# A three-layer masked attention and graph kernel on eight cores: the graph layer's x and n transposed whole into one bank, and its four instruction lists written in another order

## The chip, the cores and the metric

The kernel runs on the eight cores of one Trainium2 chip. Each core takes 16 of the 128 graphs and works alone: nothing is exchanged between cores. The time is that of the slowest core, in microseconds (us) of device time. A profile shows one execution on its slowest core: TensorE (PE, with its weight loads as PEld), VectorE (DVE), ScalarE (ACT), GpSimd (POOL) and SyncE (SP), which only issues transfers.

## What is computed

Input x holds 128 graphs of 128 nodes with 256 features each, all in float32; adj is their 0/1 adjacency. Three layers of masked attention (4 heads of 64) come first, then a graph layer with 8 heads of 32. Each layer's result is added to its input and normalised over the features. In the attention layers the mask keeps the neighbours. The graph layer, cut to what matters:

```python
sm = score_mask[:, None, :, :]; keep = ~sm[..., 0:1]
m = embs @ map_w.T + map_b
sem = m.reshape(b, s, h, dk).transpose(0, 2, 1, 3)
n = sem / jnp.maximum(norm(sem), COS_EPS)
cos_adj = ((n @ n.T) * ~sm) > THRESHOLD
q, k = m @ q_w.T + q_b, m @ k_w.T + k_b          # by heads
p_attn = softmax(where(sm, NEG, q @ k.T / sqrt(dk))) * keep
adj = cos_adj * p_attn
Ax = adj @ (embs @ gcn_map_w.T + gcn_map_b)       # by heads
out = relu((Ax @ gcn_W.T) / (adj.sum(-1) + 1))
x = layernorm(x + out)
```

## The kernel before

A core's 16 graphs are eight units of two graphs: unit u has the pair of a step t and a stream s (t = u // 2, s = u % 2). An attention iteration `it` handles both streams of one step; there are 12 (three layers of four steps), the last of them is `LAST` (11). The graph layer then goes unit by unit, u = 0 to 7; iteration numbers from `ATTN_ITS` (12) on name its layer norms.

Each engine has one instruction queue, worked through in order, and waits on semaphores at the head of each function. In the graph layer the order is written out by hand, as one list of calls per engine in a function `graph_layer()`: POOL L460 on, TensorE L993 on, ScalarE L1355 on, VectorE L1856 on. Nothing reorders them: an instruction that waits holds up all that stand behind it on its engine.

The first part of each list mixes the end of the attention layers with the start of the graph layer (the entry). The steps in it:

- Attention, iteration LAST: `scores` (TensorE), `maxima` (VectorE: mask added, row maxima), `exps` (ScalarE, four heads of one graph), `normalise` (VectorE takes the reciprocals, then multiplies graph 1; POOL multiplies graph 0), `transpose_probs` (TensorE) into two banks, `pt0` and `pt1` (VectorE and ScalarE copy one bank each), `weighted_values` (TensorE), `ot_hi` and `ot_lo` (ScalarE and VectorE split the result in two float32r parts), `project_out` (TensorE), `residual` and `statistics` (VectorE), `rstd_of` (ScalarE), `norm_rows` (POOL).
- Graph unit u: `graph_transpose_x` (TensorE), `graph_xt_hi` and `graph_xt_lo` (ScalarE, VectorE), `graph_map_value` for two graphs (TensorE) and `map_value_rows` (VectorE), `graph_project_q` and `_k` with their evictions `graph_q` and `graph_k` on ScalarE. For n: `squares` (POOL), `head_squares` (VectorE), `inverse_norms` (ScalarE), `normalised` (POOL), `transpose_n` (TensorE), `graph_n` (ScalarE).
- A job (u, half) is four heads: `job` (TensorE, 32 products for scores and cosines), `job_maxima`, `graph_exps` (ScalarE), `row_fold` (POOL, in three halvings) and `row_sums` (VectorE), `job_gates` (VectorE), `transpose_gates` (TensorE), `gates_both` (ScalarE). Then `gated_values`, `out_copy`, `transpose_out`, `output_scale`, `output_rows`, `output_sum`, and the norm.

PSUM has eight banks. Banks 4 to 7 hold a job's scores; the other four are `WORK = (2, 3, 0, 1)`: q and map_value(u, 0) use WORK[0], k and map_value(u, 1) use WORK[1], the gates use WORK[2] and WORK[3], the transposed output WORK[3]. A transpose of 128x128 is made as two halves of 64 rows of the input, each into its own bank (`transpose_half`, L553). Graph x goes so into banks 2 and 3, n into banks 0 and 1.

`keep_busy_first` and `keep_busy` (L973, L977) issue products of the identity with itself, whose result nobody reads: five in all, near the end of TensorE's list.

Of the kernel before, what the change touches and what calls it, by code (L numbers as in the profile page):

```python
# [33 lines left out]
def build(nc, x, adj, attn_w, attn_bo, gcn_w, gcn_cols, gcn_map_rows, gcn_tail, out):  # L34
# [16 lines left out]
    with ExitStack() as ctx:  # L51
# [288 lines left out]
        def _(pool):  # L340
# [117 lines left out]
            def graph_layer():  # L458
# [19 lines left out]
                norm_rows(LAST, 0)  # L478
# [4 lines left out]
                norm_rows(LAST, 1)  # L483
# [4 lines left out]
                norm_rows(ATTN_ITS, 0)  # L488
# [3 lines left out]
                output_sum(2)  # L492
                squares(5)
                row_fold(3, 1)
                normalised(5)
                row_fold(4, 0)
                row_fold(4, 1)
                squares(6)
                norm_rows(ATTN_ITS, 1)
                output_sum(3)  # L500
                normalised(6)
                row_fold(5, 0)
                row_fold(5, 1)
                norm_rows(ATTN_ITS + 1, 0)
# [17 lines left out]
        def _(pe):  # L522
# [257 lines left out]
            def graph_transpose_x(u):  # L780
# [55 lines left out]
            def transpose_n(u):  # L836
# [153 lines left out]
            def graph_layer():  # L990
# [100 lines left out]
                transpose_n(7)  # L1091
                transpose_gates(6, 0)
# [6 lines left out]
                keep_busy_first(2)  # L1099
                keep_busy(3)  # L1100
# [11 lines left out]
        def _(act):  # L1112
# [125 lines left out]
            def graph_xt_hi(u):  # L1238
# [4 lines left out]
                if u > 1:  # L1243
                    act.wait_ge(g_k_psum, u - 1)
                act.activation(halves(xt[s][HI].rearrange("p c n -> p (c n)")),
                               psum[:, bank:bank + 2, 0:GB * P].rearrange("p a (g i) -> p a g i", i=HP), ACT.Copy) \
                   .then_inc(g_xt_hi_ready, 1)
# [891 lines left out]
```

## Time and profile before

| | us |
|---|---|
| median of 3 runs | 353.37 (352.67 to 376.28) |
| the profiled execution | 352.7 |
| its span on the slowest core | 350.9 (cores: 348.4 to 350.9) |

| engine | busy us | share of the span |
|---|---|---|
| TensorE | 322.7 | 92% |
| VectorE | 269.9 | 77% |
| ScalarE | 250.5 | 71% |
| POOL | 173.0 | 49% |

The attention layers take the span's first 207 us and keep TensorE nearly full. The graph layer with its entry takes the rest. In the chain of work that ended last, TensorE has 72% of the span, VectorE 14%, ScalarE 7%. The granted clock of TensorE is given as a share of 2.4 GHz: 1.00 is that, 0.50 is 1.2 GHz. Idle time of an engine matters only where another waits for what it will do next; so the rows of the section below are mostly those in which an engine sat idle, with what ended the wait.

### The profile page before, as it was taken

The page shows a single profiled execution, that of the slowest core. Times are in us where ns is not written, and L with a number is a line of the kernel's source. Part 1 is how long each engine was busy: PE and PEld are TensorE (multiplying, and loading weights), DVE is VectorE, ACT ScalarE, POOL GpSimd, SP SyncE. Part 2 cuts the span into 40 slices and gives each one's busy share as a digit, 9 for nine tenths or more (in the row PEclk, how much of TensorE's full clock was granted, in tenths as well). Part 3 has the DMA queues.
Part 4 walks back from the last instruction along what each step waited for, and adds up shares of the span by engine and source line. Part 5 has one row for each costly group of instructions (what it writes and reads, how often), then busy time and mean ns, then how long its engine had stood idle before and what let it go on. Part 6 is the DMA issues. An engine that isn't in the chain of part 4 may idle for free.

```text
span 350.9 us, 10536 instructions; the slowest of 8 cores (348.4 to 350.9 us)
## 1 busy us (share of the span) xinstructions
PE 322.7 (92%) x3778; PEld 285.2 (81%) x3778; DVE 269.9 (77%) x1315; ACT 250.5 (71%) x804; POOL 173.0 (49%) x256
## 2 busy tenths in 40 slices
PE   7999999999999999999999998687989889998683
PEld 6879898989899998989989997676768767777562
DVE  2555888868688888676768758655898999899786
ACT  2486968687777777786777847552769688788863
POOL 0133354555555454444414334551866857778872
PEclk9999999999999999999999999989999999999956
DMA  6840000004000000060000000000000000001012
GB/s 161 243 123 2 2 2 1 3 3 115 22 2 2 4 0 2 2 168 17 2 2 3 0 2 3 1 3 0 4 1 2 2 34 2 3 32 36 29 34 90
DMA packets 11988, 10.13 MB, mean 29 GB/s; under 512 B 2976, under 2 KB 11936, under 8 KB 11936
## 3 DMA queue, kind: packets, MB, share of 16 engines
q1 hardware_dynamic: 11936, 9.46, 9.5%
q8 instruction: 30, 0.49, 0.6%
q14 instruction: 22, 0.18, 0.2%
HBM read 7.36 MB, written 2.10 MB: 27 GB/s over the span
## 4 chain that ended last, share of the span: by engine, by line
PE 72%; DVE 14%; ACT 7%; POOL 2%; issue 2%; DMA 2%; SPq 0%; DVEq 0%
PE psum L532 44%; PE psum L556 8%; PE psum L682 7%; PE psum L645 6%; ACT probs_all L1297 3%; DVE gated_all L1723 3%; DVE probs_all L1709 3%; PE psum L874 3%; DMA raw_w<-in_attn_w 2%; DVE map_value L1684 1%; PE psum L704 1%; ACT kt L1267 1%; ACT probs_t_all L1303 1%; PE psum L968 1%; POOL probs_all L364 1%
## 5 line engine op out<-in xcount | busy, mean ns | idle before, releaser
L1166 ACT ACTIVATE probs_all<-probs_all,neg_max 128x128 f32<-128x128 f32 x192 | 74.4, 391 | 7.5 <-DVE neg_max L1543 7.5
L385 POOL TENSOR_SCALAR x_rows<-y_sum,neg_mean,rstd 128x256 f32<-128x256 f32 x62 | 34.2, 561 | 47.2 <-ACT rstd L1191 43.5
L364 POOL TENSOR_TENSOR probs_all<-probs_all,rcp 128x512 f32<-128x512 f32 x24 | 25.0, 1042 | 57.5 <-DVE rcp L1553 57.4
L1297 ACT ACTIVATE probs_all<-probs_all,neg_max 128x128 f32<-128x128 f32 x120 | 39.2, 393 | 13.0 <-DVE neg_max L1709 12.8
L1543 DVE CUSTOM_DVE_ANT_0 probs_all<-psum,attn_mask 128x128 f32<-128x128 f32 x192 | 41.5, 285 | 1.3 <-PE psum L645 1.3
L373 POOL TENSOR_TENSOR x_keep<-x_rows,bias_rows 128x512 f32<-128x512 f32 x24 | 31.4, 1309 | 21.8 <-DVE y_sum L1577 21.8
L1166 ACT ACTIVATION_READ_ACCUMULATOR probs_all<-probs_all,neg_max 128x1 f32 x192 | 36.5, 190 | 0.0
L1160 ACT ACTIVATE v_rows<-psum 128x512 f32<-128x512 f32 x24 | 14.3, 597 | 27.5 <-PE psum L532 27.5
L1531 DVE TENSOR_TENSOR xt_lo<-psum,xt_hi 128x512 fp32r<-128x512 f32 x24 | 15.7, 687 | 21.2 <-ACT xt_hi L1119 21.2
L1709 DVE CUSTOM_DVE_ANT_0 probs_all<-psum,graph_mask 128x128 f32<-128x128 f32 x120 | 27.9, 285 | 4.3 <-PE psum L874 4.3
L1723 DVE SCALAR_TENSOR_TENSOR gated_all<-psum,probs_all 128x128 f32<-128x128 f32 x120 | 28.5, 286 | 1.6 <-ACT probs_all L1297 1.1
L645 PE MATMUL psum<-kt,qt 64*128 64x128 f32 x384 | 27.1, 280 | 0.0
L1553 DVE RECIPROCAL rcp<-row_sum 128x4 f32<-128x4 f32 x48 | 8.1, 172 | 24.4 <-ACT probs_all L1166 24.4
L682 PE MATMUL psum<-probs_t_all,v_rows 128*64 128x128 f32 x384 | 24.3, 281 | 0.0
L532 PE MATMUL psum<-xt_hi,g_hi 128*128 128x256 f32 (+1 forms) x96 | 24.1, 333 | 0.0
L1583 DVE BATCH_NORM_STATS2 bn<-y_sum 128x6 f32<-128x256 f32 x62 | 23.2, 417 | 0.7
L645 PEld LDWEIGHTS psum<-kt,qt 64*128 64x128 f32 x384 | 23.4, 188 | 0.1
L1556 DVE TENSOR_TENSOR probs_all<-probs_all,rcp 128x512 f32<-128x512 f32 x24 | 22.8, 950 | 0.8
L532 PE MATMUL psum<-xt_hi,w_hi 128*128 128x512 f32 (+1 forms) x72 | 21.9, 385 | 1.1 <-DVE xt_lo L1531 0.5
L532 PE MATMUL psum<-xt_lo,g_hi 128*128 128x256 f32 (+1 forms) x96 | 22.9, 319 | 0.0
L532 PE MATMUL psum<-xt_hi,g_lo 128*128 128x256 f32 (+1 forms) x96 | 22.8, 319 | 0.0
L682 PEld LDWEIGHTS psum<-probs_t_all,v_rows 128*64 128x64 f32 x384 | 21.4, 140 | 1.6 <-issue 0.2
(147 smaller groups left out, 937.4 us busy)
## 6 DMA issues: line engine op xcount, KB each, us to landing
x_rows<-in_x SPq DMA_DIRECT2D x8, 256.0 KB, 5.4
raw_w<-in_attn_w SPq DMA_DIRECT2D x2, 1024.0 KB, 7.5
out<-x_rows SPq DMA_DIRECT2D x7, 256.0 KB, 2.3
raw_w<-in_attn_w SPq DMA_DIRECT2D x4, 256.0 KB, 6.7
raw_w<-in_gcn_w SPq DMA_DIRECT2D x1, 1024.0 KB, 7.4
bias_rows<-in_attn_bo SPq DMA_DIRECT2D x3, 128.0 KB, 3.8
mask_words<-in_adj SPq DMA_DIRECT2D x8, 32.0 KB, 5.3
raw_g<-in_gcn_w SPq DMA_DIRECT2D x1, 256.0 KB, 7.3
```

The source lines that it names most:

```text
L364: pool.tensor_tensor(probs[s][:, 0], probs[s][:, 0], rcp[s][:, 0:H].unsqueeze(2).to_broadcast([P, H, N]), ALU.mult).then_inc(probs_ready[0 ...
L373: pool.tensor_tensor(x_keep[s][:].rearrange("p (b f) -> p b f", b=GB), x_rows[:, it % NT, s], bias_rows[:].unsqueeze(1).to_broadcast([P, G ...
L385: last = pool.tensor_scalar(x_rows[:, it % NT, s, b], y_sum[s][:, b * D:(b + 1) * D], neg_mean[s][:, b:b + 1], rstd[s][:, b:b + 1], ALU.ad ...
L532: last = pe.matmul(dst, left[a](c), right[b](c), start=(k == 0), stop=(k == n - 1))
L556: return pe.transpose(psum[:, bank + a, o * HP:(o + 1) * HP], rows[half], ident[half, half])
L645: last = pe.matmul(psum[:, score_bank(it, s) + r, o:o + N], qt[s][rows, c, b * N:(b + 1) * N], kt[s][rows, c, b * N:(b + 1) * N], start=Tr ...
L682: last = pe.matmul(psum[r * DH:(r + 1) * DH, WV_BANK[s], o:o + N], v_rows[it % 2][s][:, v:v + DH], probs_t[s][:, r, c * GB + b, :], start= ...
L1166: last = act.activation(probs[s][:, b, h, :], probs[s][:, b, h, :], ACT.Exp, scale=-1.0, bias=neg_max[s][:, b * H + h:b * H + h + 1], accu ...
L1297: act.activation(job_probs[half][:, b, r], job_probs[half][:, b, r], ACT.Exp, scale=-1.0, bias=neg_max[half][:, b * 4 + r:b * 4 + r + 1]). ...
L1543: last = dve.tensor_tensor_reduce(probs[s][:, r, h, :], psum[:, score_bank(it, s) + r, h * N:(h + 1) * N], attn_mask[:, it % NT, s, h % GB ...
L1709: dve.tensor_tensor_reduce(job_probs[half][:, b, r], SCORE[:, r, b * N:(b + 1) * N], graph_mask[:, t, s, b], 1.0, FAR, ALU.add, ALU.min, n ...
L1723: last = dve.scalar_tensor_tensor(gated[half][:, b, r], SCORE[:, r, o:o + N], THRESHOLD, job_probs[half][:, b, r], ALU.is_gt, ALU.mult, ac ...
```

## The change

Two things change, both in the graph layer. First, the transposes of x (from unit 2 on) and of n (all units) are made whole, four of 128x128 in one bank in place of eight halves in two, and the evictions read one bank straight. The waits of all functions stay as they are. The gates and the attention layers keep their halves.

```diff
+            def transpose_full(bank, o, rows):
+                return pe.transpose(psum[:, bank, o * N:(o + 1) * N], rows, ident[:])
...
             def graph_transpose_x(u):
...
-                        for a in range(2):
-                            last = transpose_half(4 if u == 1 else 2, c * GB + b, x_rows[:, t, s, b, c * P:(c + 1) * P], a)
+                        rows = x_rows[:, t, s, b, c * P:(c + 1) * P]
+                        if u > 1:
+                            last = transpose_full(WORK[0], c * GB + b, rows)
+                        else:
+                            for a in range(2):
+                                last = transpose_half(4 if u == 1 else 2, c * GB + b, rows, a)
...
             def transpose_n(u):
...
-                        for a in range(2):
-                            last = transpose_half(WORK[2], c * GB + b, n_rows[s][:, b, c * P:(c + 1) * P], a)
+                        last = transpose_full(WORK[2], c * GB + b, n_rows[s][:, b, c * P:(c + 1) * P])
...
             def graph_xt_hi(u):
...
+                if u > 1:
+                    act.activation(hi, psum[:, WORK[0], :], ACT.Copy).then_inc(g_xt_hi_ready, 1)
...
             def graph_n(u):
...
-                act.activation(halves(flat_m[u % 2]),
-                               psum[:, BACK, 0:GB * P].rearrange("p a (g i) -> p a g i", i=HP), ACT.Copy) \
-                   .then_inc(g_n_ready, 1)
+                act.activation(flat_m[u % 2], psum[:, WORK[2], :], ACT.Copy).then_inc(g_n_ready, 1)
...
             def graph_xt_lo(u):
...
+                if u > 1:
+                    dve.tensor_tensor(lo, psum[:, WORK[0], :], hi, ALU.subtract).then_inc(g_xt_lo_ready, 1)
```

Second, the four lists hold the same calls in another order. On TensorE only two things move:

```diff
                 transpose_probs(LAST, 0)
-                job(0, 0)
                 weighted_values(LAST, 1)
                 weighted_values(LAST, 0)
+                job(0, 0)
...
                 transpose_n(7)
+                keep_busy_first(2)
+                keep_busy(3)
...
                 transpose_gates(7, 0)
-                keep_busy_first(2)
-                keep_busy(3)
                 transpose_last_gates(0)
```

On the other three most moves are in the entry. Further moves that the prediction speaks of, first on POOL:

```diff
+                row_fold(0, 0)
+                norm_rows(LAST, 0)
                 squares(1)
+                norm_rows(LAST, 1)
                 normalised(1)
-                row_fold(0, 0)
```

On ScalarE:

```diff
-                graph_exps(1, 0, 3)
                 graph_q(2)
                 graph_k(2)
+                graph_exps(1, 0, 3)
...
+                graph_q(7)
                 inverse_norms(7)
-                graph_q(7)
```

On VectorE:

```diff
+                row_sums(1, 1)
+                output_scale(1)
                 job_maxima(2, 0, 0)
                 job_maxima(2, 0, 1)
-                row_sums(1, 1)
                 graph_xt_lo(4)
...
-                output_scale(1)
-                output_rows(1)
                 map_value_rows(4, 1)
+                output_rows(1)
...
+                statistics(ATTN_ITS + 2, 0)
                 job_maxima(7, 0, 0)
```

VectorE's queue in the entry before, from the last row maxima of the attention (ahead of the first row here) to the copies of the transposed probabilities. ot_lo is `ot_lo`, rcp and the probs_all row after it are `normalise`, y_sum is `residual`, bn and mean_var are `statistics`:

```order
L1684 TENSOR_TENSOR map_value<-psum,row_bias 128x512 x2
L1568 TENSOR_TENSOR ot_lo<-psum,ot_hi 128x512 x2
L1553 RECIPROCAL rcp<-row_sum 128x4 x2
L1556 TENSOR_TENSOR probs_all<-probs_all,rcp 128x512
L1693 TENSOR_REDUCE head_sq<-square 128x16
L1577 TENSOR_TENSOR y_sum<-psum,x_keep 128x512 x2
L1553 RECIPROCAL rcp<-row_sum 128x4 x2
L1556 TENSOR_TENSOR probs_all<-probs_all,rcp 128x512
L1583 BN_STATS bn<-y_sum 128x6 x2
L1587 BN_AGGR mean_var<-bn 128x2 x2
L1583 BN_STATS bn<-y_sum 128x6 x2
L1587 BN_AGGR mean_var<-bn 128x2 x2
```

And the same stretch of the change:

```order
L1561 RECIPROCAL rcp<-row_sum 128x4
L1576 TENSOR_TENSOR ot_lo<-psum,ot_hi 128x512
L1694 TENSOR_TENSOR map_value<-psum,row_bias 128x512
L1576 TENSOR_TENSOR ot_lo<-psum,ot_hi 128x512
L1694 TENSOR_TENSOR map_value<-psum,row_bias 128x512
```

Then come the row maxima of `maxima(LAST, 0, 1)`, and behind them:

```order
L1561 RECIPROCAL rcp<-row_sum 128x4
L1585 TENSOR_TENSOR y_sum<-psum,x_keep 128x512
L1703 TENSOR_REDUCE head_sq<-square 128x16
L1591 BN_STATS bn<-y_sum 128x6 x2
L1595 BN_AGGR mean_var<-bn 128x2 x2
L1585 TENSOR_TENSOR y_sum<-psum,x_keep 128x512
L1561 RECIPROCAL rcp<-row_sum 128x4
L1564 TENSOR_TENSOR probs_all<-probs_all,rcp 128x512
L1561 RECIPROCAL rcp<-row_sum 128x4
L1564 TENSOR_TENSOR probs_all<-probs_all,rcp 128x512
L1591 BN_STATS bn<-y_sum 128x6 x2
L1595 BN_AGGR mean_var<-bn 128x2 x2
```

The first ot_lo moves ahead of both map_value rows, one of the four sets of maxima moves behind them, a residual stands before head_sq, and the two multiplies of probs_all come as a pair, next to last before the statistics and the copies.

ScalarE's queue in the entry before, from the copies of the transposed probabilities of LAST-1. probs_all, row_sum is `exps`, ot_hi is `ot_hi`, log_sq and inv_norm are `inverse_norms`, log_var and rstd are `rstd_of`:

```order
L1166 ACTIVATE probs_all,row_sum<-probs_all,neg_max 128x128 x4
L1182 ACTIVATE ot_hi<-psum 128x512
L1166 ACTIVATE probs_all,row_sum<-probs_all,neg_max 128x128 x4
L1182 ACTIVATE ot_hi<-psum 128x512
L1166 ACTIVATE probs_all,row_sum<-probs_all,neg_max 128x128 x4
L1277 ACTIVATE log_sq<-head_sq,floor_col 128x16
L1279 ACTIVATE inv_norm<-log_sq 128x16
L1166 ACTIVATE probs_all,row_sum<-probs_all,neg_max 128x128 x4
L1258 ACTIVATE qt<-psum,fused_b 128x256 x2
L1267 ACTIVATE kt<-psum,fused_b 128x256 x2
L1284 ACTIVATE m_rows<-psum 128x2x4x64
L1174 ACTIVATE probs_t_all<-psum 128x8x64 x2
```

And in the change:

```order
L1173 ACTIVATE probs_all,row_sum<-probs_all,neg_max 128x128 x4
L1189 ACTIVATE ot_hi<-psum 128x512 x2
L1173 ACTIVATE probs_all,row_sum<-probs_all,neg_max 128x128 x8
L1287 ACTIVATE log_sq<-head_sq,floor_col 128x16
L1289 ACTIVATE inv_norm<-log_sq 128x16
L1173 ACTIVATE probs_all,row_sum<-probs_all,neg_max 128x128 x4
L1195 ACTIVATE log_var<-mean_var,eps_col 128x2
L1198 ACTIVATE rstd<-log_var 128x2
L1268 ACTIVATE qt<-psum,fused_b 128x256 x2
L1294 ACTIVATE m_rows<-psum 128x512
L1181 ACTIVATE probs_t_all<-psum 128x8x64
L1195 ACTIVATE log_var<-mean_var,eps_col 128x2
```

Both ot_hi follow the first set of exponentials, and one set of exponentials now stands behind log_sq and inv_norm, which wait for head_sq. A log_var and rstd stand before qt and another between m_rows and the last copy of the probabilities.

TensorE's queue in the tail, of the change, from the last n transposes (the rows with ident alone are the idle products):

```order
L560 MATMUL psum<-ident,n_rows 128x128 x4
L975 MATMUL psum<-ident 128x128 x5
L556 MATMUL psum<-ident,gated_all 128x64 x16
L881 MATMUL psum<-kt,qt 128x128 x8
L881 MATMUL psum<-m_rows 128x128 x8
L556 MATMUL psum<-ident,gated_all 128x64 x16
L910 MATMUL psum<-probs_t_all,map_value 32x128 x16
L881 MATMUL psum<-kt,qt 128x128 x8
L881 MATMUL psum<-m_rows 128x128 x8
L920 MATMUL psum<-ident,out_t 128x128 x4
L556 MATMUL psum<-ident,gated_all 128x64 x16
L556 MATMUL psum<-ident,probs_all 128x64 x16
```

Before, those idle products stood between the gated_all row and the probs_all row that end this list.

## Rows read from the trace of the kernel before

**Rows 1.** Windows: us; busy us (instructions) per engine, granted clock, DMA; 207 to 328.

```profile
207.00:245.00 38.00, 30.48 (x347) 27.46 (x347) 25.10 (x102) 20.88 (x72) 13.81 (x20) 0.96 0.01 2
...
277.00:328.00 51.00, 45.52 (x720) 37.68 (x720) 48.37 (x334) 43.92 (x121) 38.03 (x56) 1.00 0.07 23
```

**Rows 2.** Chain that ended last, entry: start us, us, what.

```profile
216.04 0.69 DVE map_value L1684
...
219.13 1.46 POOL square L416
...
222.66 1.04 POOL probs_all L364
...
224.58 1.20 POOL n_rows L443 x2
```

**Rows 3.** TensorE timeline, entry: start us, us, instructions, idle before and releaser.

```profile
211.05 1.97 PE L682 MATMUL psum<-probs_t_all,v_rows 128*64 128x128 f32 x32
...
217.38 0.50 PE L532 MATMUL psum<-w_hi,ot_hi 128*128 128x256 f32 x2 [1.38 <-DVE ot_lo L1568]
...
225.92 0.46 PE L556 MATMUL psum<-ident,n_rows 64*128 64x64 f32 x8 [2.58 <-POOL n_rows L443]
...
229.79 2.68 PE L682 MATMUL psum<-probs_t_all,v_rows 128*64 128x128 f32 x32
233.90 0.50 PE L532 MATMUL psum<-w_hi,ot_hi 128*128 128x256 f32 x2 [1.43 <-DVE ot_lo L1568]
...
237.97 0.70 PE L532 MATMUL psum<-g_hi,xt_hi 128*128 128x512 f32 x2 [0.95 <-DVE y_sum L1577]
...
244.76 0.46 PE L556 MATMUL psum<-ident,x_rows 64*128 64x64 f32 x8 [0.93 <-ACT kt L1267]
245.15 0.73 PE L874 MATMUL psum<-kt,qt 32*128 32x128 f32 x16
```

**Rows 4.** Windows, as rows 1: the clock after the wait and in the tail.

```profile
228.00:230.00 2.00, 2.00 (x34) 1.77 (x36) 0.57 (x1) 1.28 (x5) 0.97 (x2) 0.50 0.03 8
...
334.00:344.00 10.00, 8.87 (x102) 7.74 (x106) 8.71 (x53) 6.01 (x24) 6.56 (x10) 0.50 0.09 29
```

**Rows 5.** TensorE timeline: four whole transposes and what follows them.

```profile
259.58 0.65 PE L913 MATMUL psum<-ident,out_t 128*128 128x128 f32 x4
259.99 0.71 PE L532 MATMUL psum<-g_hi,xt_hi 128*128 128x512 f32 x2
```

**Rows 6.** Lines, 240 to 351 us: group, forms, count, busy us, mean ns, idle.

```profile
L427 POOL TENSOR_TENSOR fold<-probs_all 128x512 f32<-128x512 f32 x15 | 19.2, 1280 | 5.1 <-ACT probs_all L1297 4.9
...
L1693 DVE TENSOR_REDUCE head_sq<-square 128x16 f32<-128x512 f32 x7 | 4.8, 680 | 1.2 <-POOL square L416 1.2
...
L1338 ACT ACTIVATE out_t<-psum 128x512 f32<-128x512 f32 x7 | 4.1, 587 | 0.1
L1284 ACT ACTIVATE m_rows<-psum 128x512 f32<-128x512 f32 x7 | 4.1, 582 | 1.4 <-PE psum L556 1.4
```

**Rows 7.** VectorE timeline, entry: the two multiplies of the probabilities.

```profile
218.10 1.57 DVE L1556 TENSOR_TENSOR probs_all<-probs_all,rcp 128x512 f32<-128x512 f32 x1
...
223.68 0.69 DVE L1556 TENSOR_TENSOR probs_all<-probs_all,rcp 128x512 f32<-128x512 f32 x1
```

**Rows 8.** TensorE timeline, middle.

```profile
257.30 0.46 PE L556 MATMUL psum<-ident,x_rows 64*128 64x64 f32 x8 [0.48 <-ACT kt L1267]
...
270.90 0.73 PE L532 MATMUL psum<-g_hi,xt_hi 128*128 128x512 f32 x2 [0.25 <-DVE xt_lo L1674]
...
276.59 0.47 PE L556 MATMUL psum<-ident,n_rows 64*128 64x64 f32 x8 [0.85 <-DVE scaled L1755]
```

**Rows 9.** TensorE timeline, tail.

```profile
327.93 0.71 PE L556 MATMUL psum<-ident,gated_all 64*128 64x64 f32 x16 [1.30 <-ACT m_rows L1284]
...
339.18 2.50 PE L968 MATMUL psum<-ident 128*128 128x128 f32 x10
```

**Rows 10.** ScalarE timeline, tail: the copy that the last gates wait for.

```profile
339.90 1.00 ACT L1303 ACTIVATE probs_t_all<-psum 128x1024 f32<-128x1024 f32 x1
```

More of the change, by code:

```diff
@@ L482, in graph_layer @@
                 row_fold(1, 1)
-                norm_rows(LAST, 1)
+                norm_rows(ATTN_ITS, 0)
                 normalised(3)
@@ L492, in graph_layer @@
                 output_sum(2)
+                norm_rows(ATTN_ITS, 1)
                 squares(5)
@@ L502, in graph_layer @@
                 row_fold(5, 0)
+                output_sum(4)
                 row_fold(5, 1)
-                norm_rows(ATTN_ITS + 1, 0)
                 squares(7)
@@ L1355, in graph_layer @@
             def graph_layer():
+                rstd_of(LAST - 2, 0)
+                rstd_of(LAST - 2, 1)
                 v_out(LAST, 1)
@@ L1383, in graph_layer @@
                 graph_exps(0, 0, 3)
+                rstd_of(LAST, 0)
                 graph_q(1)
+                rstd_of(LAST, 1)
                 graph_k(1)
@@ L1389, in graph_layer @@
                 graph_exps(0, 1, 1)
[L1390 removed]
                 graph_exps(0, 1, 2)
+                graph_exps(0, 1, 3)
                 graph_n(1)
[L1393 removed]
                 gates_both(0, 0)
@@ L1418, in graph_layer @@
                 graph_exps(2, 0, 2)
-                rstd_of(ATTN_ITS, 0)
-                inverse_norms(3)
                 graph_exps(2, 0, 3)
@@ L1437, in graph_layer @@
                 inverse_norms(4)
+                rstd_of(ATTN_ITS, 1)
                 out_copy(2)
@@ L1455, in graph_layer @@
                 graph_exps(4, 1, 0)
-                rstd_of(ATTN_ITS, 1)
                 rstd_of(ATTN_ITS + 1, 0)
@@ L1469, in graph_layer @@
                 graph_k(6)
+                inverse_norms(6)
                 out_copy(4)
                 graph_xt_hi(7)
-                inverse_norms(6)
+                rstd_of(ATTN_ITS + 1, 1)
                 graph_exps(5, 1, 0)
@@ L1478, in graph_layer @@
                 gates_both(5, 0)
-                rstd_of(ATTN_ITS + 1, 1)
                 graph_exps(6, 0, 0)
@@ L1494, in graph_layer @@
                 gates_both(6, 0)
+                rstd_of(ATTN_ITS + 2, 0)
                 graph_exps(7, 0, 0)
@@ L1500, in graph_layer @@
                 out_copy(6)
-                rstd_of(ATTN_ITS + 2, 0)
                 last_exps(0, 0)
@@ L1886, in graph_layer @@
                 job_gates(0, 0, 0)
+                residual(LAST, 0)
                 job_gates(0, 0, 1)
@@ L1889, in graph_layer @@
                 job_gates(0, 0, 3)
-                residual(LAST, 0)
-                residual(LAST, 1)
                 statistics(LAST, 0)
                 map_value_rows(1, 0)
+                row_sums(0, 0)
+                residual(LAST, 1)
                 map_value_rows(1, 1)
+                statistics(LAST, 1)
                 head_squares(1)
@@ L1927, in graph_layer @@
                 map_value_rows(3, 1)
-                statistics(LAST, 1)
                 job_gates(1, 1, 1)
@@ L2005, in graph_layer @@
                 map_value_rows(6, 0)
+                map_value_rows(6, 1)
                 job_maxima(5, 0, 0)
+                row_sums(4, 0)
                 job_maxima(5, 0, 1)
-                map_value_rows(6, 1)
                 job_maxima(5, 0, 2)
@@ L2015, in graph_layer @@
                 job_gates(5, 0, 3)
-                row_sums(4, 0)
                 row_sums(4, 1)
+                statistics(ATTN_ITS + 1, 1)
                 output_scale(4)
@@ L2028, in graph_layer @@
                 job_gates(5, 1, 3)
-                statistics(ATTN_ITS + 1, 1)
                 map_value_rows(7, 0)
+                map_value_rows(7, 1)
                 row_sums(5, 0)
                 job_maxima(6, 0, 0)
-                map_value_rows(7, 1)
                 job_maxima(6, 0, 1)
@@ L2062, in graph_layer @@
                 job_gates(7, 0, 3)
-                statistics(ATTN_ITS + 2, 0)
                 output_scale(6)
```

88 lines of the change are left out of this document (41 added, 47 removed).

## The prediction

> **What bounds the kernel now.** I read the views in this order: busy time by stretch, the chain of work that ended last, TensorE's timeline with its idle times, then the timelines of ScalarE, VectorE and GpSimd at the places where TensorE waits. Three parts of the graph layer differ. The entry (207 to 245 us) holds TensorE 30.5 us of 38 and VectorE 25.1: no engine is full, so the time goes into waits [rows 1]. From 277 to 328 us VectorE is busy 48.4 us of 51 and is the bound [rows 1]. The tail is a chain at half clock.
>
> In the entry the chain runs from the second map_value (ends 216.73) through POOL's square, which only starts at 219.13 because POOL's normalise stands before it, and through a second normalise on POOL (222.66) to n_rows, ending at 225.8 [rows 2]. TensorE waits for this: idle 1.38 us before project_out, 2.58 before the n transposes, 1.43 before the second project_out, 0.95 before map_value(1,0); together 6.34 us [rows 3]. After the 2.58 us wait the granted clock of TensorE was 0.50 in 228 to 230 us, which is 1.2 of its 2.4 GHz [rows 4]. The 32 products of weighted_values took 2.68 us there and 1.97 at the full clock just before [rows 3].
>
> **Part by part.**
>
> *Whole transposes.* Eight half transposes take 0.39 us from the start of the first to the start of what follows (244.76 to 245.15) [rows 3]. Four whole 128x128 transposes of out_t take 0.41 (259.58 to 259.99) [rows 5]. There are 14 changed places (six x, eight n), so 14 x 0.02 = 0.3 us of TensorE time, most of it in waits. The eviction by ScalarE is the same size: m_rows from two banks 582 ns, out_t from one bank 587 ns [rows 6]; xt_hi and xt_lo keep their 128x512 elements too. No wait in the code is relaxed by the bank that comes free, so I take 0; bounds -0.3 to +0.3.
>
> The Trainium skill, "TensorE: Matmul & The Clock Gate", Part 3: Packing small matmuls, says that matmuls in different row groups run concurrently, by which two halves cost about one and a whole transpose, with twice the columns, would cost about twice as much. By that rule the four would take 0.78 us instead of 0.39 and the sum below would lose 14 x 0.39 = 5.5 us; the trace's own whole transposes do not agree.
>
> *Entry, first wait (1.38 us).* VectorE now does ot_lo(LAST-1,0) before map_value_rows(0,0), no longer behind both map_value_rows and the last set of maxima. ot_hi no longer waits behind a set of exps. So project_out's operand is ready at about 214.9, before TensorE is done with map_value (216.0). I count 1.38 gained.
>
> *Entry, second wait (2.58 us).* square starts when POOL is free and map_value is there, 216.8, not 219.13: maxima(LAST,0,1) and the recip for POOL's normalise no longer stand ahead. With 1.04 us for 128x512 on POOL [rows 2], 0.68 for head_sq [rows 6] and 0.6 for a residual before it, and about 2.0 for Ln, Exp, norm_cap and n_rows (1.20 of it in [rows 2]), n_rows is ready at 221.3 to 221.8. TensorE was done with q and k at 225.92 - 2.58 = 223.34 [rows 3] and will be at 223.34 - 1.38 = 221.96. So the whole 2.58 goes, and what is late next is TensorE's own queue.
>
> *Entry, price of the new order.* exps(LAST,0,1) now run behind inverse_norms(0), which needs head_sq: by the estimate above from 219.7 to 221.2, where before they were the second of the four sets. The VectorE multiply normalise(LAST,0,1) moves behind normalise(LAST,1,1) and ends near 223.1. Behind it wait transpose_probs(LAST,0) on TensorE, statistics(LAST-1,1) and both pt0 on VectorE, rstd_of and pt1(LAST,0) on ScalarE, and so weighted_values. I walk it, with 0.6 to 0.7 us for each transposition, copy and multiply, 1.0 for statistics and 1.9 for weighted_values: probabilities transposed 224.0, pt0 pair done 225.6, weighted_values done 226.6, ot_lo(LAST,0) done 228.0 to 228.4 against 233.90 before: 5.5 to 5.9 us. The new waits inside (about 0.1, 0.8 and 0.9 us, less an old 0.25) cost some 1.5. The multiply on VectorE took 1.57 us while POOL was at its own normalise and 0.69 when POOL had just ended [rows 7]; two more such meetings would cost up to 1.8.
>
> *Entry, rest.* job(0,0) is put behind weighted_values, so ot_hi and ot_lo of LAST start earlier and job is hidden by them. residual(LAST,0) comes after two gates instead of eight, so y_sum is there when the second project_out ends: the 0.95 wait goes. The 1.43 wait is covered by job. Without the 2.58 us of idle time the clock should stay up: worth 0.7 us on weighted_values [rows 3], and, as an estimate, about as much on the job before it at the same clock (32 products at 0.50), with the transposes some 1.6. Sum: 6.34 + 1.6 - 1.0 (new waits, of which part lies under the 1.43 already counted) = 7.0. By the walk: 5.7 + 0.95 + 0.3 = 7.0 at x(2)'s transposition, 244.76 before [rows 3]. Bounds: 4.0 if the clock falls all the same and both meetings on the port happen, 8.0 with no new wait.
>
> *Middle (245 to 277).* exps(1,0,3) go behind q(2) and k(2), which frees the 0.48 us wait for kt; statistics(LAST,1), row_sums(0,0), row_fold(0,0) and two norm_rows lie in the entry now, where VectorE and POOL were idle, so xt_lo(4) is earlier (0.25), and output_scale(1) before job_maxima(2,0,0) makes scaled(1) ready for the n transposes (0.85) [rows 8]. Sum 1.6, bounds 0 and 2.0. The cover of output_scale(1) is VectorE's idle time before that job; row_sums(1,1) there waits for POOL's row_fold(1,1), which I place at 267.1 where the job's scores come at 268.6. If that cover is gone, each microsecond of lateness is a microsecond of the chain.
>
> *277 to 328.* The same work on the full engine in nearly the same order [rows 1]; 2.6 us idle in all. I take 0, bounds -1.5 to +1.
>
> *Tail.* The five idle products took 2.50 us at half clock, right before the last transposes [rows 9]. They now lie in the 1.30 us wait for m_rows [rows 9], where ten records at full clock fit (1.25). The last gates then wait for ScalarE's copy, which ends at 339.90 + 1.00 = 340.9 [rows 10], against 339.18 + 2.50 = 341.68: 0.7 gained. statistics(ATTN_ITS+2,0) and graph_q(7) leave the queue before job 7: 0.5, and up to 1.0 if job(7,1), just after 334, runs at the full clock. Against it the last few products and transposes may stay at 0.50, the clock of 334 to 344 us [rows 4], 0.3 longer. Sum 1.0, bounds -0.5 and 2.0.
>
> **Sum.** 7.0 + 1.6 + 0 + 1.0 = 9.6 us. The profiled execution took 352.7 us (span 350.9), 0.7 below the runs' median of 353.37. 352.7 - 9.6 = 343.1, and 343.8 as a median.
>
> **The rivals.**
>
> *Half is given back (347 to 350 us).* The entry brings only 4 to 5 us because the exps and the multiplies on the port come late, the clock still falls, and the middle brings nothing: 353.4 - 4.5 = 348.9. For it: many small new waits in one queue each; VectorE's 1.57 us multiply. Against: the walk leaves every removed wait more than 0.3 us of slack. Chance 0.22.
>
> *Packing decides.* Whole transposes cost twice the halves: 343.8 + 5.5 = 349.3 us. For it: the halves do sit in two row groups. Against: out_t's whole transposes at 0.41 us [rows 5]. The page of the Trainium skill named above would have it so. Chance 0.03.
>
> *The redrawn lists do nothing (353 us).* The waits belong to something else, such as POOL's own length. Against: POOL is idle 24 us of 38 in the entry [rows 1]. Chance 0.03.
>
> *Slower (360 us).* Row sums now stand ahead of the next maxima at six places, and a row sum needs the last of POOL's three folds. The first takes 1.28 us [rows 6]; with the two of half and a quarter of the size I count 2.6. If VectorE waits out a whole fold at all six: 343.8 + 6 x 2.6 = 359.4. It is slower than before from 1.6 us of wait per place. For it: POOL gets norm_rows put ahead of folds at unit 4. Against: most of these folds end over 1 us ahead. Chance 0.04.
>
> **How the numbers follow.** Forecast as in the sum 0.68. About 2% is what a measurement tells from no change, so the bound of faster is 346.3 us. Of the forecast's own range (340.5 to 347) nearly all is below it, and a little of the first rival: faster 0.70, same 0.25, slower 0.05. The low end has all three parts near their upper bounds (8.0 + 2.0 + 2.0 = 12, less a little); the high end takes in the half-given-back case: 340.5 to 350.
>
> **What would show it.** Right: TensorE's idle time before the n transposes of unit 0 under 0.5 us, no 0.50 clock at that point, x(2)'s transposition near 237.8 us, the four whole transposes at 0.4 us, VectorE over 90% in the 51 us before the tail, idle products outside the last 12 us. Wrong: row_sum waiting for fold on VectorE, log_sq holding ScalarE while exps wait, or a later entry with the same waits under other names.

## The result and the profile after

The changed kernel takes 342.86 us (median of 4 runs, 342.44 to 343.59); its ratio to the kernel before is 0.971 [0.968, 0.975], so it is 2.9% faster, 10.1 us of 353. The forecast was 343.8. On eight cores some executions have cores at a clearly lower granted clock and take longer: times and ratios here are of the others, and a kernel's mean core span is taken over all its cores, of all runs, whose granted clock was above 0.96. The profiled execution has a span of 341.8 us on core 3 (cores: 338.9 to 341.8).

The two profiles are of different cores, and graph x(0) and x(1) are transposed at 207.39 us before and at 208.75 after. Counted from there:

| from the start of x(0) to | before | after | gained in the stretch | forecast |
|---|---|---|---|---|
| the transposes of x(2) (end of the entry) | 37.37 | 29.89 | 7.5 | 7.0 |
| the transposes of n(3) (end of the middle) | 69.20 | 59.78 | 1.9 | 1.6 |
| the transposes of n(7) | 118.78 | 108.70 | 0.7 | 0 |
| the end of the span | 143.5 | 133.05 | 0.4 | 1.0 |

These are the slowest cores. In the changed kernel x(2) comes 29.85 to 29.89 us from x(0) on all eight cores; before, it came at 35.76 on core 2 and at 36.83 to 37.37 on the other seven, so the entry's gain is 5.9 to 7.5 us, by core. From the transposes of n(7) to the end of the span it is 24.2 us before (mean of eight cores, 23.1 to 25.3) and 24.1 after (23.8 to 24.4): averaged over the cores the tail gave nothing.

TensorE's timeline after, in the entry (start us, us, instructions, idle before and its releaser), answers to [rows 3]:

```profile
217.20 0.41 PE L532 MATMUL psum<-w_hi,ot_hi 128*128 128x256 f32 x2
...
222.96 0.60 PE L560 MATMUL psum<-ident,n_rows 128*128 128x128 f32 x4
223.49 1.57 PE L556 MATMUL psum<-ident,probs_all 64*128 64x64 f32 x32
225.35 1.97 PE L686 MATMUL psum<-probs_t_all,v_rows 128*64 128x128 f32 x32 [0.29 <-DVE probs_t_all L1570]
227.25 0.73 PE L881 MATMUL psum<-kt,qt 32*128 32x128 f32 x16
227.80 0.62 PE L881 MATMUL psum<-m_rows 32*128 32x128 f32 x16
228.74 0.51 PE L532 MATMUL psum<-w_hi,ot_hi 128*128 128x256 f32 x2 [0.32 <-DVE ot_lo L1576]
...
231.80 0.70 PE L532 MATMUL psum<-g_hi,xt_hi 128*128 128x512 f32 x2
...
238.64 0.66 PE L560 MATMUL psum<-ident,x_rows 128*128 128x128 f32 x4 [0.93 <-ACT kt L1277]
239.23 0.73 PE L881 MATMUL psum<-kt,qt 32*128 32x128 f32 x16
```

The waits of 1.38, 2.58 and 0.95 us are gone, the one of 1.43 is 0.32, and weighted_values takes 1.97 us in place of 2.68. The wait for kt of 0.93 stands as it was.

Windows after (us; busy us and instructions of PE, PEld, DVE, ACT, POOL; granted clock; DMA) answer to [rows 1, 4]:

```profile
207.00:238.00 31.00, 29.95 (x348) 27.33 (x346) 25.44 (x107) 21.69 (x75) 18.08 (x28) 1.00 0.01 2
228.00:230.00 2.00, 1.68 (x26) 1.49 (x21) 1.83 (x12) 0.98 (x3) 0.65 (x1) 1.00 0.01 4
...
270.00:319.00 49.00, 45.65 (x692) 38.34 (x690) 47.36 (x322) 43.02 (x119) 36.03 (x51) 1.00 0.06 19
323.00:330.00 7.00, 4.93 (x84) 3.90 (x84) 6.34 (x41) 4.46 (x19) 5.13 (x7) 0.76 0.12 40
330.00:336.00 6.00, 3.67 (x52) 2.88 (x52) 5.30 (x31) 4.24 (x15) 2.37 (x6) 0.72 0.01 3
```

In the entry TensorE is busy 29.95 us of 31, where it was 30.48 of 38: it is now the bound there. At 228 to 230 the clock is 1.00. From 270 to 319 VectorE is busy 97% (95% before), still the bound. In the tail the clock is 0.72 to 0.76.

TensorE's timeline after, middle and tail, answers to [rows 8, 9]:

```profile
250.66 0.66 PE L560 MATMUL psum<-ident,x_rows 128*128 128x128 f32 x4
...
264.00 0.73 PE L532 MATMUL psum<-g_hi,xt_hi 128*128 128x512 f32 x2 [0.40 <-DVE xt_lo L1684]
...
268.53 0.66 PE L560 MATMUL psum<-ident,n_rows 128*128 128x128 f32 x4
...
317.95 1.28 PE L975 MATMUL psum<-ident 128*128 128x128 f32 x10
319.16 0.71 PE L556 MATMUL psum<-ident,gated_all 64*128 64x64 f32 x16
...
325.24 1.24 PE L881 MATMUL psum<-kt,qt 32*128 32x128 f32 x16 [1.05 <-DVE gated_all L1733]
326.25 1.08 PE L881 MATMUL psum<-m_rows 32*128 32x128 f32 x16
...
332.07 1.12 PE L556 MATMUL psum<-ident,probs_all 64*128 64x64 f32 x16 [2.21 <-ACT probs_t_all L1311]
333.33 1.94 PE L944 MATMUL psum<-probs_t_all,map_value 128*32 128x128 f32 x32
```

The waits for kt (0.48) and scaled (0.85) in the middle are gone; the one for xt_lo(4) is 0.40 in place of 0.25. The idle products fill the old wait of 1.30 us, but job(7,1), the last transposes and the last products run at half clock. The last transposes do so on all eight cores (1.07 to 1.12 us), job(7,1) throughout on four.

### The profile page after: what moved, and what is told of

Its sections match the earlier page's. It is cut to its first block, busy times and chain, and to the rows that moved or that the text cites. A ratio compares the mean times of both kernels' runs of the same rounds, so it can differ in the third digit from the quotient of the medians.

```text
span 341.8 us, 10424 instructions; the slowest of 8 cores (338.9 to 341.8 us)
## 1 busy us (share of the span) xinstructions
PE 321.1 (94%) x3722; PEld 285.8 (84%) x3722; DVE 269.0 (79%) x1315; ACT 250.9 (73%) x804; POOL 172.6 (50%) x256
## 4 chain that ended last, share of the span: by engine, by line
PE 68%; POOL 12%; ACT 6%; DVE 6%; issue 5%; DMA 1%; POOLq 0%; DVEq 0%
PE psum L532 44%; PE psum L556 6%; PE psum L686 6%; PE psum L649 6%; POOL fold L427 4%; POOL fold L431 3%; POOL y_sum L454 1%; POOL n_rows L443 1%; PE psum L881 1%; ACT probs_all L1305 1%; DMA x_rows<-in_x 1%; PE psum L708 1%; ACT probs_all L1173 1%; ACT probs_all L1317 1%; POOL square L416 1%
## 5 line engine op out<-in xcount | busy, mean ns | idle before, releaser
L1305 ACT ACTIVATE probs_all<-probs_all,neg_max 128x128 f32<-128x128 f32 x120 | 39.2, 393 | 10.3 <-DVE neg_max L1719 10.1
L427 POOL TENSOR_TENSOR fold<-probs_all 128x512 f32<-128x512 f32 x15 | 19.2, 1282 | 13.6 <-ACT probs_all L1305 13.6
L532 PE MATMUL psum<-xt_hi,g_hi 128*128 128x256 f32 (+1 forms) x96 | 24.2, 333 | 0.0
L686 PE MATMUL psum<-probs_t_all,v_rows 128*64 128x128 f32 x384 | 23.6, 276 | 0.3 <-DVE probs_t_all L1570 0.3
L1591 DVE BATCH_NORM_STATS2 bn<-y_sum 128x6 f32<-128x256 f32 x62 | 23.2, 417 | 0.7
L649 PEld LDWEIGHTS psum<-kt,qt 64*128 64x128 f32 x384 | 23.4, 188 | 0.1
L532 PE MATMUL psum<-xt_hi,g_lo 128*128 128x256 f32 (+1 forms) x96 | 22.9, 320 | 0.0
L532 PE MATMUL psum<-xt_lo,g_hi 128*128 128x256 f32 (+1 forms) x96 | 22.9, 319 | 0.0
```

Source lines behind the costliest of these rows:

```text
L427: pool.tensor_tensor(fold[:, half], p[:, :, 0:n], p[:, :, n:N], ALU.add).then_inc(fold_step, 1)
L532: last = pe.matmul(dst, left[a](c), right[b](c), start=(k == 0), stop=(k == n - 1))
L649: last = pe.matmul(psum[:, score_bank(it, s) + r, o:o + N], qt[s][rows, c, b * N:(b + 1) * N], kt[s][rows, c, b * N:(b + 1) * N], start=Tr ...
L686: last = pe.matmul(psum[r * DH:(r + 1) * DH, WV_BANK[s], o:o + N], v_rows[it % 2][s][:, v:v + DH], probs_t[s][:, r, c * GB + b, :], start= ...
L1305: act.activation(job_probs[half][:, b, r], job_probs[half][:, b, r], ACT.Exp, scale=-1.0, bias=neg_max[half][:, b * 4 + r:b * 4 + r + 1]). ...
```

## The experiments

Each ratio is to the kernel before on the same chip; one thousandth of it is 0.35 us.

### Which of the two edits brings the time

The new lists with the old halves, and the old lists with whole transposes.

> The new lists with the half transposes of before. My theory: the lists bring all of the gain, so this is within 0.5 us of the changed kernel, 342.5 to 343.5. Rival (the new lists need the whole transposes or the rival on packing): halves would be 3 to 5 us faster than the changed kernel, or 2 us and more slower if the single bank matters.

> The four lists of before with the whole transposes of x and n. My theory (four whole transposes take the place of eight halves in the same time, 0.41 us against 0.39, and no wait is relaxed): within 0.5 us of the kernel before, about 353. Rival (packing decides: a whole transpose costs twice its two halves, 0.39 us more at each of 14 places): up to 5.5 us slower, 356 to 359, and four x transposes 0.8 us from start to what follows.

Measured: lists alone 342.72 us, 0.971 [0.968, 0.974]; transposes alone 353.52 us, 1.003 [1.001, 1.005]. So the lists bring all. In the old lists the whole transposes cost little: 0.2 to 1.7 us by the ratio, nothing in the mean core span (349.7 us with and without), and 0.45 us in the trace, where n(7) comes 119.23 us from x(0) against 118.78. In the new lists nothing can be seen. TensorE's timeline with whole transposes in the old lists shows two kinds of place:

```profile
245.30 0.66 PE L560 MATMUL psum<-ident,x_rows 128*128 128x128 f32 x4 [0.93 <-ACT kt L1277]
245.88 0.73 PE L881 MATMUL psum<-kt,qt 32*128 32x128 f32 x16
...
248.86 0.60 PE L560 MATMUL psum<-ident,n_rows 128*128 128x128 f32 x4
249.22 0.71 PE L532 MATMUL psum<-g_hi,xt_hi 128*128 128x512 f32 x2
```

Start to start, four whole transposes take 0.58 us where a job's products follow and 0.36 where the split products (128x512) do; halves take 0.39 in both places (244.76 to 245.15 in [rows 3], and 248.23 to 248.62 before). A row of out_t with its 0.41 [rows 5] was of the second kind only. There is a third kind, once: at n(0), where the transposes of the probabilities follow, halves take 0.28 us (225.92 to 226.20 before) and whole ones 0.56 (226.35 to 226.91 in this run). Whether what follows makes the difference, or which rows are transposed, was not tried.

### Entry or rest

Whole transposes in both; the lists new up to the transposes of x(2) and old behind them, and the other way round.

> Whole transposes, the new lists up to the transposition of x(2), the old ones behind it. My theory: the entry carries 7.0 us by my sum (7.5 by the two traces), so 345.5 to 346.5. Rival (entry gain needs the later lists, half is given back): 348 to 350.

> Whole transposes, the old lists up to the transposition of x(2), the new ones behind it; what the new lists had moved into the entry stands where it stood. My theory: about 1.5 to 3 us are left for the middle and the tail, 350.5 to 352. Rival (the middle's gain came only from the work moved into the entry): 353 or more.

Measured: entry 345.61 us, 0.980 [0.977, 0.982]; rest 350.99 us, 0.995 [0.993, 0.997]. That is 7.2 and 1.7 us, 8.9 together, of 10.1: some 1.2 us come only with both. x(2) starts 29.89 us from x(0) with the new entry, as in the changed kernel, and 37.40 with the new rest. The 1.2 us lie in the middle: from x(2) to the transposes of n(3) it is 31.83 us before, 31.97 with the new entry alone, 31.25 with the new rest alone and 29.89 with both. With the new rest alone the folds and norm_rows that had moved into the entry are back in POOL's list, and TensorE waits for POOL at n(2):

```profile
263.89 0.63 PE L560 MATMUL psum<-ident,n_rows 128*128 128x128 f32 x4 [0.97 <-POOL n_rows L443]
```

### VectorE's order at the first wait

```diff
+maxima(LAST, 0, 1)
+map_value_rows(0, 0)
+map_value_rows(0, 1)
 normalise(LAST, 0, 0)
 ot_lo(LAST - 1, 0)
-map_value_rows(0, 0)
 ot_lo(LAST - 1, 1)
-map_value_rows(0, 1)
-maxima(LAST, 0, 1)
```

> The changed kernel with one move of VectorE's entry undone: maxima(LAST,0,1) and both map_value_rows stand ahead of both ot_lo's again. My step says that this move took the 1.38 us wait of TensorE before project_out: then that wait comes back, 1.2 to 1.6 us before the first project_out, x(2) starts 1.2 to 1.6 us later from x(0), and the ratio is 0.975 (1.3 to 1.5 us more than the changed kernel's 0.9714). Rival 1: ScalarE's exps did it (ot_hi no longer behind a set): no wait comes back, 0.9714. Rival 2: square on POOL, which now reads map_value early, gives part of it back: the wait is 1.4 us but the n transposes get no wait of their own, x(2) only 0.7 us later.

Measured: 344.65 us, 0.976 [0.974, 0.978], 1.7 us slower than the changed kernel. On TensorE:

```profile
218.34 0.51 PE L532 MATMUL psum<-w_hi,ot_hi 128*128 128x256 f32 x2 [1.44 <-DVE ot_lo L1576]
```

The wait is back and x(2) comes 1.6 us later from x(0), at 31.51: this move took the first wait, not ScalarE's exps, and nothing behind gave it back.

### The job's place

```diff
 transpose_probs(LAST, 0)
+job(0, 0)
 weighted_values(LAST, 1)
 weighted_values(LAST, 0)
-job(0, 0)
```

> The changed kernel with job(0,0) ahead of weighted_values again. Theory (job waits for kt on ScalarE, which is now behind both copies of the probabilities, and weighted_values and all behind it wait with it): kt is there at 226.5 in the trace, 1.2 us after weighted_values could start, plus 1.15 us for the job, so 2 to 2.7 us slower, 345 to 346. Rival (the move of the job was without effect): 343.

Measured: 345.37 us, 0.980 [0.979, 0.982], 3.0 us slower. TensorE's timeline on the slowest core:

```profile
224.84 1.24 PE L881 MATMUL psum<-kt,qt 32*128 32x128 f32 x16 [1.76 <-ACT kt L1277]
...
226.87 2.64 PE L686 MATMUL psum<-probs_t_all,v_rows 128*64 128x128 f32 x32
...
230.93 0.51 PE L532 MATMUL psum<-w_hi,ot_hi 128*128 128x256 f32 x2 [1.43 <-DVE ot_lo L1576]
```

Ahead of weighted_values the job meets a wait of 1.76 us for kt, which ScalarE's new order evicts behind the copies of the probabilities; TensorE falls to half clock (1.24 and 2.64 us for 0.73 and 1.97), and the 1.43 us wait for ot_lo returns. x(2) comes 33.78 us from x(0), 3.9 later than in the changed kernel. But the clock fell on two of the eight cores only. On the other six the job runs at full clock behind the same wait (core 5):

```profile
226.02 0.73 PE L881 MATMUL psum<-kt,qt 32*128 32x128 f32 x16 [1.70 <-ACT kt L1277]
```

There x(2) comes at 32.15 to 32.21 us, 2.3 later. So the order itself is worth 2.3 us of the entry's 7.5, and 1.6 more wherever the clock falls with it.

### What the clock costs in the entry

The kernel before, with ten products of the identity in the 2.58 us wait: `idle_products(WORK[0], 10)` ahead of `transpose_n(0)`.

> The kernel before, with ten products of the identity (20 records, about 2.4 us at full clock) in TensorE's 2.58 us wait before the n transposes of unit 0; no list is changed otherwise. Theory (the idle time brings the clock down and that costs 1.6 us in job and weighted_values): the granted clock stays at 1.00 in 226 to 232 us and the time falls by 1 to 1.6 us on the cores that fell, about 351.3. Rival (the clock falls for another reason, or what it costs is hidden): no change, 352.6.

The ratio came out at 0.999 [0.995, 1.003], too wide to tell. The mean core span tells: 348.0 us against 349.4 in the kernel before on the same chip, 1.5 us less. TensorE's timeline:

```profile
222.53 2.39 PE L968 MATMUL psum<-ident 128*128 128x128 f32 x20
225.27 0.46 PE L556 MATMUL psum<-ident,n_rows 64*128 64x64 f32 x8 [0.35 <-POOL n_rows L443]
...
228.25 1.97 PE L682 MATMUL psum<-probs_t_all,v_rows 128*64 128x128 f32 x32
```

And its window:

```profile
226.00:232.00 6.00, 4.30 (x91) 3.76 (x88) 3.18 (x9) 3.61 (x10) 3.45 (x6) 1.00 0.01 3
```

The clock stays at 1.00, weighted_values take 1.97 us for 2.68, and x(2) starts 35.78 us from x(0) against 37.37. The low clock behind the wait cost 1.6 us in the entry, beside the wait itself, on the slowest core. On all eight cores of this run x(2) comes at 35.77 to 35.82 us; in the kernel before the clock did not fall on core 2 (35.76), and over the eight cores it cost 1.2 us on average.

### The middle

```diff
-row_sums(1, 1)
-output_scale(1)
 job_maxima(2, 0, 0)
 job_maxima(2, 0, 1)
+row_sums(1, 1)
...
 job_gates(2, 0, 3)
+output_scale(1)
```

> The changed kernel with row_sums(1,1) behind the second job_maxima(2,0) and output_scale(1) behind the last job_gates(2,0,3) on VectorE, as before the change. My step: the 0.85 us wait of TensorE for scaled(1) before the n transposes of unit 3 comes back, and the ratio goes from 0.9714 to 0.9738 (0.85 us). Rival: the wait moves into VectorE's own later work, which is full from there on, so nothing changes: 0.9714; or xt_lo(4), which no longer stands behind row_sums and output_scale, comes 0.5 us earlier and half is given back: 0.9725.

Measured: 343.83 us, 0.974 [0.973, 0.976], 1.0 us slower; the ratio's interval overlaps that of the changed kernel, but the mean core span is 340.7 us against 339.6. TensorE's timeline:

```profile
269.44 0.66 PE L560 MATMUL psum<-ident,n_rows 128*128 128x128 f32 x4 [1.12 <-DVE scaled L1765]
```

The wait returns, larger than the 0.85 of before, and is not given back: n(7) still comes 1.1 us later from x(0).

### The idle products in the tail

`keep_busy_first(2)` and `keep_busy(3)` at their old place, ahead of `transpose_last_gates(0)`.

> The changed kernel with the five idle products back between the gates' transposes of the tail. My theory (they stand in the way of the last transposes by 0.7 us, less 0.3 for the clock): 0.4 to 0.7 us slower than the changed kernel, about 343.5. Rival (they keep the clock up in the tail and pay for themselves): equal or up to 0.5 us faster.

Measured: 342.20 us, 0.972 [0.970, 0.974]: by the ratio no difference from the changed kernel. TensorE's timeline:

```profile
328.65 1.38 PE L975 MATMUL psum<-ident 128*128 128x128 f32 x10
330.92 0.71 PE L556 MATMUL psum<-ident,probs_all 64*128 64x64 f32 x16 [0.88 <-ACT probs_t_all L1311]
331.98 1.08 PE L944 MATMUL psum<-probs_t_all,map_value 128*32 128x128 f32 x32 [0.36 <-DVE probs_t_all L1790]
```

Here the products take 1.38 us, not the 2.50 of [rows 9], and end before ScalarE's copy does. Behind them the gates and values run at full clock, 0.71 and 1.08 us, on this core and five others; in the changed kernel they take 1.12 and 1.94. In the profiled executions this tail is 0.9 us shorter (21.2 us from n(7) to VectorE's last normalised rows, 22.1 in the changed kernel), and to the end of the span it is 23.2 us as a mean of the eight cores (22.9 to 23.5) against 24.1. Of that the mean core spans of all runs show 0.6 us (339.0 against 339.6), of which up to 0.2 can be the other chip.

The kernel before had shown the same on half of its cores. On cores 0, 1, 2 and 5 its idle products took 2.32 to 2.50 us; on the other four they took 1.38 and ended before the copy, as on core 3:

```profile
338.05 1.38 PE L968 MATMUL psum<-ident 128*128 128x128 f32 x10
340.40 0.71 PE L556 MATMUL psum<-ident,probs_all 64*128 64x64 f32 x16 [0.97 <-ACT probs_t_all L1303]
```

### The waits that the free bank makes needless

The functions keep waits that held for two banks. Here x waits for q alone, n no longer for the scaled rows; the steps that write the other bank wait instead.

```diff
-                    pe.wait_ge(g_k_ready, u)
                     pe.wait_ge(g_q_ready, u)
...
+                elif b == 1:
+                    pe.wait_ge(g_k_ready, u)
...
-                    pe.wait_ge(scaled_ready, u - 1)
                     pe.wait_ge(out_t_ready, u - 1)
...
+                    if u > 0:
+                        pe.wait_ge(scaled_ready, u)
```

> The changed kernel using the banks that came free: x's transposition waits for q alone, and map_value's second graph waits for k; n's transposition no longer waits for scaled, and the gates' transposes do. Theory (the freed bank is worth something only where a wait is dropped): the three waits of TensorE for kt in front of x, 2.0 us in all in the changed kernel's trace, shrink; where the next product is bound by VectorE anyway little reaches the end: 341.5 to 342.5. Rival (VectorE's queue is the bound from 277 us on, so nothing moves): 342.5 to 343.2.

Measured: 341.67 us, 0.970 [0.968, 0.973], 0.4 us less than the changed kernel, with intervals that overlap; in the trace n(7) comes 0.7 us earlier from x(0). TensorE's timeline:

```profile
236.35 0.60 PE L560 MATMUL psum<-ident,x_rows 128*128 128x128 f32 x4
...
239.09 0.73 PE L532 MATMUL psum<-g_hi,xt_hi 128*128 128x512 f32 x2 [1.04 <-DVE xt_lo L1686]
```

x(2) starts 1.1 us earlier, but the wait for kt (0.93) has become one for xt_lo (1.04, was 0.31): what TensorE waits for here is now VectorE.

### The clock in the tail

The relaxed kernel, with 18 more idle products in the waits of the tail:

```diff
+keep_busy(5)
 gated_values(6)
+keep_busy(4)
 job(7, 1)
 transpose_out(6)
+keep_busy(3)
 transpose_gates(7, 0)
+keep_busy(6)
 transpose_last_gates(0)
```

> The kernel with relaxed waits, with 18 more idle products of the identity in the tail of TensorE's list: 5 before the last gated_values(6), 4 before job(7,1), 3 before the gates of (7,0), 6 before transpose_last_gates(0). Each group is meant to fit a wait of the tail (1.42, 1.05, 0.78 and 1.78 us in the kernel with relaxed waits; ten records of such products took 1.28 us at full clock). Theory (the clock of the tail costs time): job(7,1) runs in 0.73 and 0.62 us instead of 1.02 and 1.10, out_t in 0.66 for 1.11, the last gates in 0.71 for 1.11, the values in 1.08 for 1.93, together up to 2.5 us of TensorE's time, of which 1 to 1.5 us are on the path, since VectorE and ScalarE set most of the waits: 340.2 to 340.7 us, ratio 0.966. Rival (the tail is VectorE's and ScalarE's path, the clock is hidden): same as the relaxed kernel, 0.970. Rival against: the products come late and hold up what stands behind them: 0.3 us each, 0.973.

Measured: 340.74 us (340.63 to 341.32), 0.966 [0.965, 0.968]: by the ratios 1.5 us faster than the relaxed kernel, by the mean core spans (each against the kernel before on its chip) 1.0, and the fastest of all. TensorE's timeline:

```profile
323.15 1.16 PE L977 MATMUL psum<-ident 128*128 128x128 f32 x8
324.28 0.73 PE L881 MATMUL psum<-kt,qt 32*128 32x128 f32 x16
324.83 0.62 PE L881 MATMUL psum<-m_rows 32*128 32x128 f32 x16
...
330.52 0.71 PE L556 MATMUL psum<-ident,probs_all 64*128 64x64 f32 x16 [0.74 <-ACT probs_t_all L1317]
331.54 1.08 PE L946 MATMUL psum<-probs_t_all,map_value 128*32 128x128 f32 x32 [0.32 <-DVE probs_t_all L1796]
```

Windows of the relaxed kernel, and then of this one, each on its slowest core:

```profile
323.00:330.00 7.00, 4.04 (x52) 3.22 (x52) 6.64 (x44) 4.67 (x19) 3.89 (x5) 0.56 0.10 34
```

```profile
323.00:330.00 7.00, 5.96 (x87) 5.07 (x78) 6.86 (x47) 5.05 (x21) 4.68 (x5) 1.00 0.13 42
```

On the other cores the clock of this stretch is 0.50 to 0.87 in the relaxed kernel, and 1.00 on every core here. job(7,1) takes 1.2 us from its first to its last record, in the changed kernel 2.1. VectorE's last maxima start at 325.96 without a wait, and from the transposes of n(7) to the end of the last normalised rows on VectorE it is 20.84 us, in the relaxed kernel 22.11. As a mean of the eight cores, from n(7) to the end of the span, it is 23.2 us here (23.0 to 23.4), 24.2 in the relaxed kernel and 23.2 with the five products in their old place alone. Which of the four groups does it was not tried; the last of them stands in that old place.

VectorE's timeline of the changed kernel had shown the same place so:

```profile
325.10 1.07 DVE L1750 TENSOR_TENSOR total<-gate_sum,row_sum 128x16 f32<-128x16 f32 x1
...
327.49 0.29 DVE L1776 CUSTOM_DVE_ANT_0 probs_all<-psum,graph_mask 128x128 f32<-128x128 f32 x1 [0.52 <-POOL fold L431]
```

The view names POOL as the releaser, since its fold ended last of what the instruction may wait for. In the code `last_maxima` waits for an earlier fold and for job(7,1) on TensorE, whose last record ends at 326.25 + 1.08 = 327.33. With job(7,1) at full clock the wait is gone though the same fold, which ended there at 326.54, was still running: it was TensorE's clock.

## Why the forecast came out as it did, step by step

**Whole transposes at nothing: nearly.** The 14 places cost some 0.45 us in the old lists (t_only) and nothing to be seen in the new ones. The row of out_t was taken for all places, but where a job follows they take 0.58 us against 0.39, where the split products follow 0.36, and at n(0) 0.56 against 0.28. The packing rival, 5.5 us, is refuted. The Trainium skill, "TensorE: Matmul & The Clock Gate", Part 3: Packing small matmuls, has matmuls in different row groups run at the same time, from which the prediction worked out a factor of two; the trace agrees at n(0) alone, and in the two common kinds of place the factor is 1.5 and 0.9.

**First wait, 1.38: right.** It is gone, by the move named; undone it costs 1.6 to 1.7.

**Second wait, 2.58: right, with less room.** The timeline of POOL after:

```profile
218.17 1.04 POOL L416 TENSOR_TENSOR square<-map_value 128x512 f32<-128x512 f32 x1 [1.85 <-DVE map_value L1694]
...
221.23 1.19 POOL L443 TENSOR_TENSOR n_rows<-map_value,norm_cap 128x256 f32<-128x256 f32 x2
```

n_rows ends at 222.42 and TensorE comes at 222.96: 0.5 us of slack, in the time of before 221.1 against 221.6 (x(0) is 1.36 us later here), where 221.3 to 221.8 against 221.96 was forecast.

**Price of the new order: a term that was too high.** The step "the new waits inside (about 0.1, 0.8 and 0.9 us, less an old 0.25) cost some 1.5" was over-sized: the waits are 0.29 and 0.32, and the transposes of both probabilities follow the n transposes without one. In VectorE's timeline the multiplies were no 1.57 either:

```profile
221.82 1.14 DVE L1564 TENSOR_TENSOR probs_all<-probs_all,rcp 128x512 f32<-128x512 f32 x1
...
223.09 0.69 DVE L1564 TENSOR_TENSOR probs_all<-probs_all,rcp 128x512 f32<-128x512 f32 x1
```

They are 1.14 and 0.69. This is the half microsecond by which the entry gave 7.5 and not 7.0 on the slowest core. One of the signs of being wrong did appear: log_sq held ScalarE for 1.19 us until head_sq was there, with a set of exponentials behind it. They ended at 222.3, before VectorE was through with the first of these multiplies (222.96), so it cost nothing. The walk put ot_lo(LAST,0) 5.5 to 5.9 us earlier; it ends at 228.69, in the time of before at 227.3 against 233.9: 6.6 earlier.

**Clock in the entry, 1.6: right for the slowest core.** The filled wait gives 1.6 on the old lists there, and 1.2 averaged over the cores. What the forecast did not name is that the job ahead of weighted_values would itself wait for kt, 1.76 us, and on some cores bring the clock down again; that was avoided by the job's move, worth 3.0 us in the timed runs and spoken of only as cover for ot_hi and ot_lo.

**Middle, 1.6: right in place, a little small.** 1.9 in the trace; the move of output_scale(1) and row_sums(1,1) alone is 1.0 of it, where 0.85 was counted. The wait for xt_lo(4), 0.25, did not go: it is 0.40. That work of the middle had to move into the entry is borne out: without it only 0.6 of the 1.9 come.

**277 to 328, 0: gained 0.7.** It lay inside the bounds. It comes with the lists behind x(2) (n(3) to n(7) takes 49.58 us before, 49.74 with the new entry alone, 48.90 with the new rest alone); which of their moves brings it was not tried.

**Tail, 1.0: the step that failed.** The prediction had the idle products' 2.50 us on the path and took 0.7 for moving them; the runs showed none of it. The 2.50 was read on a core whose clock had fallen. On four of the eight cores of that same execution, and on six of eight in tail_old, they take 1.38 us, are covered by ScalarE's copy, and the gates behind them run at full clock. Moved, they leave a wait of 1.8 to 2.3 us in their place, and the last 16 transposes and 32 products take 1.3 us longer together, on every core. The prediction allowed 0.3 for that. The stretch gave 0.4 us on the slowest core and 0.1 averaged over the cores. job(7,1) ran at half clock in the changed kernel too, so that upper bound wasn't reached. The 0.5 for moving statistics and graph_q(7) was not tried by itself. Five products in the old place bring the tail to 23.2 us, and so do 18 more in the waits of the relaxed kernel.

**The rivals.** Half given back: no, every removed wait stayed away. Packing, and lists that do nothing: refuted by the first two runs. VectorE waiting for POOL's folds at its row sums: VectorE is 97% busy in the full stretch; it isn't there.

**Two sums.** The terms of the tail, 0.7 + 0.5 - 0.3, make 0.9 and not 1.0. The low end of the range, 340.5, is not "12, less a little": 353.4 - 12 is 341.4. The first moves the forecast by 0.1 us, the second only the range.

The total, 9.6 forecast and 10.1 measured, is closer than its parts: three stretches gave 0.3 to 0.7 us more than forecast and the tail 0.6 less. That these partly cancelled was luck.

## What to carry to other kernels

Where no engine is full, list the waits of the engine with the most work, and for each ask which instruction ahead of the releaser isn't needed yet: a few moves of short instructions took 6 us of idle time here. Price a wait with what follows it at the lower clock, and judge filler by whether the path is waiting there anyway: idle products in a wait are free, and removing them from the last wait before real work can cost as much as they took. Read such a price on all cores before using it: the slowest core is one whose clock fell, and its neighbours may show the same place without that. When a step moves, look also at what it would wait for at its own head, not only at what it hides.

## What the runs showed of the hardware beyond that

- Four whole float32 transposes took 0.36 us start to start ahead of split products of 128x512, 0.58 ahead of a job's products of 32 rows and 0.56 ahead of transposes of 64 rows; eight halves took 0.39, 0.39 and 0.28.
- A 128x16 sum of two operands in SBUF on VectorE took 1.07 us (325.10 to 326.17), where six of the kernel's eight such sums take 0.14 to 0.20, while POOL's fold ran from 324.88 to 326.14. The Trainium skill, "SBUF — State Buffer", SBUF: two separate sides, has it that such an operation waits out the whole instruction of GpSimd that began before it; the trace agrees, to 0.03 us.
- The same wait does not bring the clock down on every core. Behind one of 2.58 us it fell on seven cores of eight, behind one of 1.70 to 1.79 us on two; with ten idle products in the first it fell on none. In the tail, with waits of 0.8 to 1.8 us, 18 more of them took the clock from 0.50 to 0.87 (by core) to 1.00 on all eight between 323 and 330 us.
